# Order of ring banks, query splits, stores and first loads in a fused attention and FFN layer

**Profiler page.** One profiled execution on the slowest core, in us unless ns is written; L12 is line 12 of the kernel. 1 busy time (PEld: TensorE's weight loads), 2 busy tenths in 40 slices (PEclk: granted clock), 3 DMA queues, 4 the chain that ended last, 5 costly groups with the idle time before them and its releaser, 6 DMA issues.

```text
span 746.9 us, 13261 instructions
## 1 busy us (share of the span) xinstructions
PE 686.0 (92%) x4304; PEld 309.7 (41%) x4304; DVE 557.4 (75%) x1801; ACT 359.2 (48%) x511; POOL 228.9 (31%) x382
## 2 busy tenths in 40 slices
PE   4689789999998989898989999999999999999997
PEld 2334434444443434343434334344334345555553
DVE  5679788867785868686879999999995175666665
ACT  2202556565554656464656666676676711111111
POOL 0027513132424351424243142143152132222221
PEclk9869999999999999998989999999999999999999
DMA  8641444443312160711070755910000049900001
GB/s 256 156 81 58 94 60 65 83 63 77 129 38 82 38 118 21 128 68 39 16 123 31 110 76 82 127 48 18 17 33 17 16 117 174 189 29 28 29 29 56
DMA packets 38343, 56.32 MB, mean 75 GB/s; under 512 B 6648, under 2 KB 20088, under 8 KB 38144
## 3 DMA queue, kind: packets, MB, share of 16 engines
q1 hardware_dynamic: 33896, 44.98, 32.0%
q0 software_dynamic: 1792, 6.29, 2.5%
q10 hardware_dynamic: 2592, 4.26, 1.6%
HBM read 35.72 MB, written 19.79 MB: 74 GB/s over the span
## 4 chain that ended last, share of the span: by engine, by line
PE 76%; DVE 11%; ACT 5%; DMA 3%; issue 3%; POOL 1%; SPq 1%; POOLq 0%; DVEq 0%; ACTq 0%
PE psum L728 18%; PE psum L680 16%; PE psum L710 11%; PE psum L756 7%; PE psum L627 7%; PE psum L778 6%; PE psum L707 4%; DVE psum L1091 3%; ACT work L913 3%; DVE negm L1096 3%; PE psum L773 2%; PE psum L788 2%; DMA x_sb<-in_x 1%; DMA q_dram<-arena 1%; PE psum L765 1%
## 5 line engine op out<-in xcount | busy, mean ns | idle before, releaser
L913 ACT ACTIVATE work<-psum 128x1024 f32<-128x1024 f32 (+1 forms) x320 | 289.0, 943 | 157.0 <-PE psum L710 122.2
L1091 DVE CUSTOM_DVE_ANT_0 psum<-psum,future 128x384 f32<-128x384 f32 (+3 forms) x512 | 238.8, 514 | 48.0 <-PE psum L680 44.5
L680 PE MATMUL psum<-k_op,arena 106*128 106x512 bf16 (+3 forms) x768 | 216.0, 335 | 26.0 <-DVE negm L1091 8.1
L1096 DVE TENSOR_REDUCE negm<-psum 128x1 f32<-128x512 f32 x256 | 167.2, 687 | 26.8 <-PE psum L680 23.9
L728 PE MATMUL psum<-work,v_op 128*32 128x512 f32 (+3 forms) x1536 | 168.1, 511 | 13.7 <-POOL work L1280 13.7
L1280 POOL TENSOR_SCALAR_AFFINE_SELECT work<-work 128x512 f32<-128x512 f32 x128 | 80.9, 637 | 285.7 <-ACT work L913 285.7
L710 PE MATMUL psum<-arena,k_op 109*128 109x512 bf16 (+3 forms) x640 | 157.6, 317 | 1.9 <-ACT work L913 1.4
L680 PEld LDWEIGHTS psum<-k_op,arena 106*128 106x128 bf16 x768 | 70.6, 98 | 171.3 <-DVE negm L1091 65.0
L627 PE MATMUL psum<-arena,wqkv_sb 128*128 128x256 f32 (+3 forms) x240 | 87.7, 473 | 1.3 <-ACT arena L835 1.3
L707 PE MATMUL psum<-arena,k_op 116*128 116x128 bf16 x512 | 84.9, 223 | 2.7 <-ACT arena L835 1.5
L710 PEld LDWEIGHTS psum<-arena,k_op 109*128 109x128 bf16 x640 | 59.7, 98 | 43.2 <-ACT work L913 13.8
(11 more groups left out here) (87 smaller groups left out, 466.1 us busy)
## 6 DMA issues: line engine op xcount, KB each, us to landing
arena<-q_dram SPq DMA_DIRECT2D x96, 128.0 KB, 5.6
o_dram<-o_sb SPq DMA_DIRECT2D x32, 256.0 KB
q_dram<-arena POOLq DMA_DIRECT2D x16, 384.0 KB, 3.2
arena<-o_dram SPq DMA_DIRECT2D x32, 128.0 KB, 8.8
arena<-rcp_dram SPq DMA_DIRECT2D x32, 128.0 KB, 9.4
out<-wqkv_sb ACTq DMA_DIRECT2D x16, 256.0 KB, 2.0
x_sb<-in_x SPq DMA_DIRECT2D x3, 1024.0 KB, 8.1
work<-in_x SPq DMA_DIRECT2D x3, 1024.0 KB, 16.9
```

Of the source, the lines that this page charges most:

```text
L680: last = nc.tensor.matmul(bank[:, a * width:(a + 1) * width], q_op[0:ROW_MAX, bass.ds(col, P)], k_op[0:ROW_MAX, b, k0:k0 + width], start=T ...
L913: nc.scalar.activation(probs[:, n % 4, heads * hp:heads * (hp + 1), 0:w], src, ACT.Exp).then_inc(exp_done, 1)
L1091: last = nc.vector.tensor_tensor_reduce(keys, keys, future[:, CH - width:CH], -1.0, 3e38, ALU.add, ALU.min, negm[:, late, 0, j * QT + t:j ...
L1096: nc.vector.tensor_reduce(dst, psum[:, bank, 0:len(js) * width].rearrange("p (a k) -> p a k", a=len(js)), AX_X, ALU.max, negate=True).then ...
```

**Starting point.**

- median of 3: 748.17 us (747.52 to 749.45)
- profiled execution: 748.7 us, span 746.9 us
- TensorE busy: 686.0 us (92%)
- VectorE busy: 557.4 us (75%)
- ScalarE busy: 359.2 us (48%)
- GpSimd busy: 228.9 us (31%)
- mean granted TensorE clock: 0.975

**Task.**

```python
x = hidden                                   # (2, 1024, 512) float32
qkv = layernorm(x) @ Wqkv                    # 32 query heads of 16, one key head, one value head
scores = einsum('bqhd,bkd->bhqk', q, k) * 16 ** -0.5
scores = where(causal, scores + slopes * (pos_k - pos_q), -1e30)
attn = einsum('bhqk,bkd->bqhd', softmax(scores), v)
x = x + attn @ Wo
y = layernorm(x)
top2 of softmax(y @ W_gate.T) over 8 experts, renormalised -> route_w
h = einsum('bnd,erd->bner', y, A)            # rank 16
x = x + y @ W_base.T + b_base + einsum('bner,eor->bno', h * route_w, B)
```

**Patch.** Of the first projections, the query items of chunk 1 stand in another order, and one item is projected in each of the steps 4 to 9. A ring bank is taken by the age of its filling: one that a projection fills in several parts comes back to the list after its last part, and slots are no longer limited in number between the parts. GpSimd splits one item in each of the steps 3 to 10, after the early zeroes; SyncE and not GpSimd issues the stores; and the first stores, loads and VectorE's pieces stand in another order. The whole diff:

```diff
--- before.py
+++ after.py
@@ -129,15 +129,17 @@
 BEFORE = tiles_turned(0) + [("q", 0, 0, None), ("kv", 0, None, None)] + tiles_turned(1) + [
     ("v", 0, None, None), ("q", 1, 0, None), ("kv", 1, None, None)]
 AMONG = {
-    0: [("v", 1, None, None)] + [("q", c, m, None) for m in (1, 2, 3) for c in (0, 1)] + tiles_turned(2),
+    0: [("v", 1, None, None)] + [("q", 0, m, None) for m in (1, 2, 3)] + [("q", 1, 1, None)] + tiles_turned(2) + [
+        ("q", 1, 2, None), ("q", 1, 3, None)],
     1: halves("kv", 2),
     2: [("v", 2, None, None)] + tiles_turned(3) + halves("q", 2, 0),
     3: halves("kv", 3) + halves("q", 3, 0),
-    4: [("v", 3, None, None)] + halves("q", 2, 1) + halves("q", 3, 1),
-    5: halves("q", 2, 2),
-    6: halves("q", 3, 2),
-    7: halves("q", 2, 3),
-    8: halves("q", 3, 3),
+    4: [("v", 3, None, None)] + halves("q", 2, 1),
+    5: halves("q", 3, 1),
+    6: halves("q", 2, 2),
+    7: halves("q", 3, 2),
+    8: halves("q", 2, 3),
+    9: halves("q", 3, 3),
 }
 USES = BEFORE + [use for k in sorted(AMONG) for use in AMONG[k]]
 N_FIRST = len(BEFORE) + len(AMONG[0])
@@ -183,17 +185,10 @@
 
     slots = [("slot", k, r) for r in range(NSL)] if k < NK else []
     total = whole + extra
-    out, done, put, inside = [], 0, 0, 0
+    out, done, put = [], 0, 0
     for w, piece in merged:
         done += w
-        upto = min(NSL - 1, round(NSL * done / (SLOTS_BY * total)))
-        if piece[0] == "side" and piece[2]:
-
-            if k:
-                upto = max(put, min(upto, put + NSB - 1 - inside))
-            inside += len(slots[put:upto])
-        else:
-            inside = 0
+        upto = min(NSL - 1, round(NSL * done / ((SLOTS_BY if k else 1) * total)))
         out += slots[put:upto]
         put = max(put, upto)
         out.append(piece)
@@ -207,27 +202,30 @@
 
 
     slot_at, use_at, last = {}, {}, [None] * NSB
-    e = 0
     for u in range(N_FIRST):
         use_at[u] = (NSB + u % (8 - NSB), ("side", u - (8 - NSB)) if u >= 8 - NSB else None)
+    banks = list(range(NSB))
     for k, order in enumerate(ORDER):
         for what, a, b in order:
-            if what == "slot" or (what == "side" and a >= N_FIRST and b == 0):
-                bank = e % NSB
-                e += 1
-                if what == "slot":
-                    slot_at[a, b] = (bank, last[bank])
-                    last[bank] = ("slot", NSL * a + b)
-                else:
+            if what == "slot":
+                bank = banks.pop(0)
+                slot_at[a, b] = (bank, last[bank])
+                last[bank] = ("slot", NSL * a + b)
+                banks.append(bank)
+            elif what == "side" and a >= N_FIRST:
+                if b == 0:
+                    bank = banks.pop(0)
                     use_at[a] = (bank, last[bank])
                     last[bank] = ("side", a)
+                if b == len(use_parts(USES[a])) - 1:
+                    banks.append(use_at[a][0])
     return slot_at, use_at
 
 
 SLOT_AT, USE_AT = places()
 
 
-SPLIT_AT = {(3, 0): 8, (4, 0): 9, (4, 1): 10, (5, 0): 11, (5, 1): 12, (6, 1): 13, (7, 1): 14, (8, 1): 15}
+SPLIT_AT = {3: 8, 4: 9, 5: 10, 6: 11, 7: 12, 8: 13, 9: 14, 10: 15}
 
 
 def uses_behind(k):
@@ -444,6 +442,19 @@
                 sp.wait_ge(side_full, TURNED[c - 2])
                 sp.dma_start(x_sb[:, c % 2], x_rows[c]).then_inc(x_in[c], 16)
 
+            def store_queries(n):
+
+                c, m = Q_ITEMS[n]
+                if n < 2:
+                    sp.wait_ge(q_split_v, n + 1)
+                else:
+                    sp.wait_ge(q_split_p, n - 1)
+                if n:
+
+                    sp.wait_ge(q_stored, 16 * n)
+                sp.dma_start(q_dram[c, :, P * m:P * (m + 1)].rearrange("a r q -> r a q"),
+                             qpart[:, n % 4]).then_inc(q_stored, 16)
+
             def load_queries(n):
 
 
@@ -523,6 +534,8 @@
                 if k >= 2:
                     store_unit(2 * k - 3, i)
                 if k < NK:
+                    if k in SPLIT_AT:
+                        store_queries(SPLIT_AT[k])
                     max_rows(2 * k, i)
                 if 1 <= k <= NK:
                     store_unit(2 * k - 2, i)
@@ -530,21 +543,26 @@
                     max_rows(2 * k + 1, i)
 
             load_x(2)
+            for n in range(2):
+                store_queries(n)
+                load_queries(n)
             load_x(3)
-            load_queries(0)
-            load_queries(1)
             load_constants(1)
-            step(0)
+            store_queries(2)
+            max_rows(0)
             load_queries(2)
-            load_queries(3)
-            step(1)
-            load_queries(4)
-            load_queries(5)
+            for n in range(3, 6):
+                store_queries(n)
+                load_queries(n)
+            store_queries(6)
+            store_queries(7)
+            max_rows(1)
             load_constants(2)
             load_constants(3)
-            step(2)
             load_queries(6)
             load_queries(7)
+            step(1)
+            step(2)
             step(3)
             sp.dma_start(wo_sb[:], wo.rearrange("(k p) n -> p k n", p=P)).then_inc(w2_in, 16)
             sp.dma_start(wb_sb[:], wb.rearrange("(k p) n -> p k n", p=P)).then_inc(w2_in, 16)
@@ -557,26 +575,27 @@
             load_queries(8)
             load_queries(9)
             step(6)
-            load_queries(10)
-            load_queries(11)
 
             sp.wait_ge(k_ready, NCH)
             sp.wait_ge(side_full, VALUES[3])
             sp.dma_start(x2_of(0), x_rows[0]).then_inc(x2_in[0], 16)
             step(7)
+            load_queries(10)
+            load_queries(11)
             step(8)
+            step(9)
             load_queries(12)
             load_queries(13)
-            step(NB + 1)
+            load_sums(0)
+            step(10)
+            store_rcps(0)
+            step(11)
             load_queries(14)
             load_queries(15)
-            load_sums(0)
-            step(NB + 2)
-            store_rcps(0)
             load_heads(0)
-            step(NB + 3)
+            step(12)
             load_heads(1)
-            for k in range(NB + 4, NK + 2):
+            for k in range(13, NK + 2):
                 step(k)
 
             sp.wait_ge(pv_done, NTI * NK)
@@ -672,7 +691,8 @@
                     pe.wait_ge(k_ready, 2 * b + (1 if r == 0 else 2))
                 if s == 0 and r in (0, EARLY_SLOTS):
 
-                    pe.wait_ge(q_in[1 if r else 0], 96 * (PAIRS * b + g + 1))
+                    n = Q_ITEMS.index((2 * b + late, g))
+                    pe.wait_ge(q_in[n % 2], 96 * (n // 2 + 1))
                 width = P * (t + 1) if kind == "diag" else CH
                 k0 = CH * late if kind == "diag" else 0
                 for a, j in enumerate(js):
@@ -1100,10 +1120,12 @@
                 dve.wait_ge(sums_in, 16 * (b + 1))
                 nc.vector.reciprocal(sums[:], sums[:]).then_inc(rcp_ready, 1)
 
-            for c in range(2):
-                statistics(c)
-                normalised(c, range(QT))
+            statistics(0)
+            normalised(0, range(QT))
+            statistics(1)
+            normalised(1, (0, 1))
             split_queries(0)
+            normalised(1, (2, 3))
             dve.wait_ge(w_in, 16 * N_W)
             for piece in range(KEY_PIECES):
                 split_keys(0, piece)
@@ -1112,11 +1134,11 @@
             dve.wait_ge(c_in, 16 * N_C)
             for r in range(NSL):
                 step(0, None, (r,))
-                if 2 <= r < 2 + KEY_PIECES:
-                    split_keys(1, r - 2)
-                if r == EARLY_SLOTS + 2:
+                if 3 <= r < 3 + KEY_PIECES:
+                    split_keys(1, r - 3)
+                if r == 10:
                     normalised(2, (0, 1))
-                if r == EARLY_SLOTS + 6:
+                if r == 12:
                     normalised(2, (2, 3))
             for r in range(NSL):
                 step(1, None, (r,))
@@ -1220,19 +1242,6 @@
 
         @block.gpsimd
         def _(pool):
-            def store_queries(n):
-
-                c, m = Q_ITEMS[n]
-                if n < 2:
-                    pool.wait_ge(q_split_v, n + 1)
-                else:
-                    pool.wait_ge(q_split_p, n - 1)
-                if n:
-
-                    pool.wait_ge(q_stored, 16 * n)
-                pool.dma_start(q_dram[c, :, P * m:P * (m + 1)].rearrange("a r q -> r a q"),
-                               qpart[:, n % 4]).then_inc(q_stored, 16)
-
             def split_queries(n):
 
 
@@ -1242,7 +1251,6 @@
                 nc.gpsimd.tensor_copy(qpart[:, n % 4, 1], q4[:, n % 2]).then_inc(q_chain, 1)
                 pool.wait_ge(q_chain, 2 * (n - 2) + 2)
                 nc.gpsimd.tensor_tensor(out=qpart[:, n % 4, 2], in0=q4[:, n % 2], in1=qpart[:, n % 4, 1], op=ALU.subtract).then_inc(q_split_p, 1)
-                store_queries(n)
 
             def plain_next():
 
```

(6 more changed lines are left out.)

**Estimate beforehand.** TensorE was taken to bound the stretch where most of the change acts, the rest being waits and a lowered clock. The sum was 748.2 - 11 - 4 - 4 - 1 = about 728 us, range 720 to 738.

**Outcome.** The edit saved 1.6% of the run time.

The changed kernel takes 735.88 us (734.06 to 736.76, four runs), where the kernel before took 747.85 us beside it (746.74 to 749.45, four runs): the ratio is 0.9839 with an interval of 0.9818 to 0.9861. So it is 12 us shorter, clear of the noise, but the gain is 1.6%, and with a limit of 2% between faster and the same it counts as the same. The profiled execution took 734.06 us, with a span of 732.3 us.

A forecast was written before the change was run, and what follows sets the result against it.

The forecast's parts named there:

- Zeroing: Attention steps: TensorE's 13.7 us of waits for GpSimd's zeroing of diagonal blocks, some behind query splits; 11 us come back.
- The clock: Three lowered slices between 300 and 400 us: full granted clock would save TensorE 6.9 us; 4 us counted.
- The ring: Banks for maxima wait for ScalarE's projection copies, 6.7 + 1.9 us; taking banks by age of filling saves 4 us.
- The start: First queries through DRAM: an earlier split and SyncE's load straight behind its store save 1 us; the transfers stay.
- SyncE off the path: SyncE's later stores of items are off the path, since rows of maxima are needed half a step or more after.
- the way to the other side: SyncE's queue holds maxima behind item transfers; two-bank ring stalls on VectorE, 18 us over nine steps: 755 us; slower, chance 0.06.

**Why the prediction was right in its direction and range, and wrong in its sum.**

The forecast was 728 us, faster than the kernel before, with 720 to 738 us as its range; the change brought 747.85 to 735.88 us. The direction is right and the range holds that, but the gain is 1.6% where 2.7% was forecast, too little to count as faster with a limit of 2%, and the forecast had put a chance of 0.04 on that. The sum behind it took 20 us of gains where the trace shows 39.4, and left out a loss of 24.5 us. That the time still fell inside the range is in part luck, as these two errors largely cancel. The main cause of the measured gain is the middle of the attention: from the output of unit 0 to that of unit 18 the changed kernel needs 287.9 us where it was 318.8, because TensorE no longer waits for zeroing behind a query split nor for the copies of half projections, and no longer runs these steps at a lowered clock. The main cause that it was not 25 us more is SyncE's queue, on which query loads held up two sets of row maxima.

- **Zeroing: right.** Of the 13.7 us that TensorE waited for GpSimd's zeroing, 11 were forecast to come back, and the waits fell to 2.2 us. With only the split put back at the end of the step before, the kernel took 743.74 us, 7.9 us more; the split held GpSimd 1.1 us less than in the kernel before, since SyncE issued the store.
- **The clock: right in kind, too small.** A clock that is no longer lowered was counted at 4 us. The same 2,140 matmuls of the middle were busy for 293.9 us before and 282.6 us after, with a granted clock of 0.97 and 1.00: 11.3 us. In the five steps of the kernel before that had both a wait of 2.4 to 3.1 us for zeroing and waits of 0.5 us for copies, the clock averaged 0.90 to 0.96 in four and 1.00 in one. With either kind of wait put back by itself (1.3 us once, or 0.5 us twice in a step) the same steps ran at 1.00, so no lowered clock was seen with the shorter waits alone. The longer wait by itself was not tried, and one step with both kinds ran at 1.00. That the 11.3 us go back to these waits is therefore argued and not shown; the other placing of the projections, one item a step, could have a part in it. The Trainium skill, "TensorE: Matmul & The Clock Gate", section "What's actually happening", says that a gate passes some of the clock's pulses depending on how busy TensorE has been recently. The trace agrees: in the changed kernel the granted clock was 1.00 from 464 to 466 us, TensorE did nothing for 8.8 us up to 471.6 us, and from 468 to 472 us the clock is 0.50, which is 1.2 of 2.4 GHz.
- **The ring: mis-sized.** The slots, the scores whose maxima VectorE takes, waited 8.6 us for ScalarE to copy projections out of the ring's banks. Half of that was forecast to end, on the thought that slots limited to two banks would wait for VectorE instead. All but 0.2 us went, and with only the old order of the banks and the old limit on slots put back the kernel took 746.09 us, 10.2 us more. The waits for VectorE's maxima that the forecast feared hardly grew: 2.8 us in the middle, from 2.1.
- **The start: mis-sized, and for a wrong reason.** One us was forecast, with "the transfers stay". The first exponential came 8.5 us earlier. The store did not leave earlier, as the forecast's own reason had it: 23.61 us where it was 22.63. But the 1 MB load of the input's chunk 3 used to leave within 0.2 us of the first item's store, and the store took 6.95 us; now it leaves after the loads and the store takes 2.53 us. With that load put back ahead of the store, in a kernel whose query loads no longer hold up maxima, the store took 6.53 us, the first exponential came at 81.16 instead of 71.78 us (81.36 in the kernel before), and the kernel took 719.04 instead of 710.67 us. Some 2 of these 8.4 us are the store's later issue in that experiment; the rest is the slower store and the half clock after a wait of 6.8 us. The trace of before had hinted at it: the DMA share was 0.94 from 24 to 28 us, beside the store, and I read the 6.95 us as the store's own.
- **SyncE off the path: the step that failed.** The forecast held the later stores and loads on SyncE to be off the path, "the rows of maxima are needed half a step or more after them", and named the queue only as the way to the other side. It cost TensorE 11.5 and 8.8 us of waiting for row maxima and, with the lowered clock around them, 13.6 and 10.9 us. In the first of the two waits SyncE itself is held: each item's loads wait for its store to land (5.4 us each), and maxima that were ready at 78.0 us were issued 12.4 us late and landed 2.6 us after that. In the second, SyncE is busy issuing 28 loads of 128 KB, so that maxima ready at 447.1 us were issued 7.8 us late, and their store then landed after 15.0 us instead of 1.4. With only the 12 query loads among these 28 issued one step earlier, the lateness was 2.4 us and the landing 10.6, TensorE did not wait, and the kernel took 722.30 us. With the early query loads simply all moved behind the first maxima that had waited it took 731.40 us, as the wait moved to the next maxima. With them spread over two steps, and those 12 loads moved too, it took 710.67 us and had no such wait. So these two waits, with the clock around them, were worth 25 us, and the change without them 37 to 39 us.
- **The way to the other side**, for 755 us, joined this queue with a ring that stalls on VectorE. The first half came true, the second did not.

On the second of these waits the Trainium skill, "DMA: Bandwidth & Descriptors", section "Queues, rings and completion order", says that each DMA engine takes its descriptors in the order of the ring, and that a transfer's semaphore is only raised after every earlier write of that engine. The trace agrees: a store of 12 KB that lands in 1.4 us at the median took 15.0 us behind 28 loads, and 11.4 us behind 30 query loads and four of constants. For the start, its section "Issuing engines are not separate DMA queues" says that transfers of any issuing engine run on the same 16 DMA engines and interleave; the trace agrees, as the store issued by GpSimd took 6.95 us beside SyncE's load of chunk 3; issued by SyncE it took 6.53 us beside that load and 2.53 us without it.

**What to carry to other kernels.**

Before putting more transfers on a queue, list for each stage what is issued between the moment at which a small, late and needed transfer becomes ready and its own issue, how long the queue's engine is held by them, and how many bytes stand ahead of it; the loads that nobody needs for two steps are the ones to move, and they must be spread, since one run of them only moves the wait to the next small transfer. Short waits of TensorE, even half a microsecond twice in a step, are worth what they add up to as long as nothing else fills the step. And when an important transfer is slow, look first at what was issued beside it.

**What the runs showed that I had not expected.**

- A transfer of 12 KB can take 15.0 us instead of 1.4 us to land with nothing wrong but the order of issues, and GpSimd, TensorE, VectorE and ScalarE then stand still, or all but.
- SyncE needs 0.47 us for most of the loads that it issues, and the 28 loads held it for 14.2 us, which made the maxima 7.8 us late before their store's slow landing began.
- Steps of the attention with one wait of 1.3 us, or with two of 0.5 us, ran at a granted clock of 1.00; of five steps with a wait of 2.4 to 3.1 us and one or two of 0.5 us, four ran at 0.90 to 0.96. At the start of the attention, a wait of 1.8 us was followed by a clock of 0.50 from 81 us, before the long wait for maxima.
